# Layer 1's mixture of experts as 22 joined units, its gates applied ahead of the down product

**Profile.** One profiled execution on the slowest core, in us unless ns is written; L12 is line 12 of the kernel. 1 busy time (PEld: TensorE's weight loads), 2 busy tenths in 40 slices (PEclk: granted clock), 3 DMA queues, 4 the chain that ended last, 5 costly groups with the idle time before them and its releaser, 6 DMA issues. The chain is left out here.

```text
span 346.9 us, 7092 instructions; the slowest of 8 cores (343.7 to 346.9 us)
## 1 busy us (share of the span) xinstructions
PE 309.9 (89%) x2488; PEld 246.8 (71%) x2506; DVE 259.9 (75%) x568; ACT 176.3 (51%) x390; POOL 174.1 (50%) x177
## 2 busy tenths in 40 slices
PE   6898799989979988989898989789989899899994
PEld 2576699986778746749798888546655566479994
DVE  3668788894699589975499995666688767469986
ACT  1565677652463658627766534125452355445631
POOL 1199805280453569111434975489824750166850
PEclk9899999999999999999999999999999999999999
DMA  7868601563000093015154000380000000360000
GB/s 175 251 183 250 155 12 47 227 176 105 2 2 1 1 281 143 3 58 217 39 220 154 1 2 0 105 306 2 3 3 0 2 2 2 102 251 13 1 2 30
DMA packets 12094, 30.60 MB, mean 88 GB/s; under 512 B 4118, under 2 KB 7963, under 8 KB 10140
## 3 DMA queue, kind: packets, MB, share of 16 engines
q1 hardware_dynamic: 12060, 30.16, 27.4%
HBM read 29.89 MB, written 0.26 MB: 87 GB/s over the span
## 5 line engine op out<-in xcount | busy, mean ns | idle before, releaser
L129 DVE TENSOR_TENSOR moe_wl<-moe_raw,moe_wh 128x768 fp32r<-128x768 f32 x39 | 42.9, 1105 | 8.0 <-ACT moe_wh L121 8.0
L121 ACT CAST moe_wh<-moe_raw 128x768 fp32r<-128x768 f32 x47 | 39.1, 839 | 6.4 <-PE L1moe_psY L2474 6.4
L2398 POOL TENSOR_TENSOR L1moe_hl<-L1moe_hf,L1moe_hh 128x256 fp32r<-128x256 f32 (+1 forms) x24 | 20.2, 842 | 30.8 <-ACT L1moe_hh L2777 30.3
L1528 ACT ACTIVATE L_pT<-L_psE 128x1024 f32<-128x1024 f32 x20 | 20.5, 1024 | 27.6 <-PE L_psE L1492 27.6
L1507 DVE TENSOR_REDUCE L_mxp<-L_psS 128x8 f32<-128x1024 f32 (+2 forms) x24 | 24.7, 1040 | 6.1 <-PE L_psS L1483 5.9
L547 POOL TENSOR_TENSOR moe_wl<-moe_raw,moe_wh 128x1024 fp32r<-128x1024 f32 x9 | 21.5, 2387 | 10.7 <-ACT moe_wh L537 10.0
L2458 PE MATMUL L1moe_psGU<-L1in_xh,moe_wh 128*128 128x256 f32 (+1 forms) x96 | 20.0, 290 | 4.2 <-issue 2.7
L537 POOL CAST moe_wh<-moe_raw 128x1024 fp32r<-128x1024 f32 x9 | 11.7, 1311 | 19.7 <-PE l_psY L704 19.7
L129 POOL TENSOR_TENSOR moe_wl<-moe_raw,moe_wh 128x768 fp32r<-128x768 f32 x10 | 18.5, 1847 | 2.8 <-DVE L3moe_hl L2398 2.5
L2458 PE MATMUL L1moe_psGU<-L1in_xh,moe_wl 128*128 128x256 f32 (+1 forms) x96 | 19.1, 280 | 0.0
L2458 PE MATMUL L1moe_psGU<-L1in_xl,moe_wh 128*128 128x256 f32 (+1 forms) x96 | 18.9, 280 | 0.0
(11 more groups left out here) (485 smaller groups left out, 1045.4 us busy)
## 6 DMA issues: line engine op xcount, KB each, us to landing
moe_raw<-in_L_pack SPq DMA_DIRECT2D x15, 1152.0 KB, 8.1
moe_raw<-in_L_attn SPq DMA_DIRECT2D x12, 512.0 KB, 6.9
moe_raw<-in_L_pack SPq DMA_DIRECT2D x2, 768.0 KB, 5.6
x<-in_x SPq DMA_DIRECT2D x1, 256.0 KB, 3.4
w_L1q<-in_L_xattn_Wq SPq DMA_DIRECT2D x1, 256.0 KB
w_L1d<-in_L_xattn_Wkv_dca SPq DMA_DIRECT2D x1, 256.0 KB
w_L1o<-in_L_xattn_Wo SPq DMA_DIRECT2D x1, 256.0 KB
w_L2q<-in_L_xattn_Wq SPq DMA_DIRECT2D x1, 256.0 KB
```

Of the source, the lines that this page charges most:

```text
L121: copy(self.c.wh[:, s], self.c.raw[:, s]).then_inc(self.s_hi, 1)
L129: ops.tensor_tensor(self.c.wl[:, s], self.c.raw[:, s], self.c.wh[:, s].bitcast(F32), ALU.subtract).then_inc(self.s_lo, 1)
L1528: nc.scalar.activation(pT[m % 2][:], psE[:], ACT.Exp, scale=SCALE).then_inc(s_ex, 1)
L2398: ops.tensor_tensor(hl[u % SETS][ch][0:rows, :], hf[m % NB][0:rows, :], hh[u % SETS][ch][0:rows, :].bitcast(F32), ALU.subtract).then_inc(s ...
```

**Starting point.**

| what | value |
|---|---|
| time before, median of three runs | 347.35 us (347.24 to 348.45) |
| span of the profiled execution, slowest core (core 4) | 346.9 us |
| spans of the eight cores | 343.7 to 346.9 us |
| mean granted TensorE clock of the cores | 0.995 to 1.000 |
| busy in the whole span: TensorE, VectorE, ScalarE, POOL | 89%, 75%, 51%, 50% |
| layer 1's experts, first gate product to last add into x | 156.0 to 220.0 us |
| first and last product into the down banks | 168.1 and 218.0 us |
| low halves of weights on VectorE, all layers | 39, busy 42.9 us |

**Computes.**

```python
def _moe_forward(x, gate_w, w_gate, w_up, w_down):
    h = x.reshape(T, d)                                   # d = 256, E = 16, K = 6, MOE_D = 176
    scores = jax.nn.softmax((h @ gate_w.T).astype(jnp.float32), axis=-1)
    topk_w, topk_idx = jax.lax.top_k(scores, K)
    cw = jnp.zeros((T, E), jnp.float32)
    cw = cw.at[jnp.arange(T)[:, None], topk_idx].add(topk_w)
    y = jnp.zeros((T, d), x.dtype)
    for e in range(E):
        g = h @ w_gate[e].T
        u = h @ w_up[e].T
        out = jax.nn.silu(g) * u @ w_down[e].T
        y = y + cw[:, e:e + 1].astype(x.dtype) * out
...
x = x + _L1_ffn_ref(_layernorm(x, axis=-1), ...)
x = x + _L2_xattn_ref(_layernorm(x, axis=-1), ctx_1024, ...)
```

**Change tried.** The 16 experts of 176 hidden rows are laid end to end, 2,816 rows, and cut into 22 units of 128 rows; a unit can hold rows of two experts. The gates are applied to the hidden rows: they are split into a high and a low part, transposed to 32 rows over the tokens, and for each unit one product of 128 rows with a selector of zeros and ones, loaded by DMA (128 x 2,816 fp32, on POOL's queue), spreads them over the unit's rows; VectorE multiplies the hidden product by that. All units then add up in two banks, one for each 128 tokens, and x gets one add from each. Gate and up products run four units ahead, the spread two. Layer 1 leaves the common function for one of its own; the query and key preparations of the next attention stand in it at other places. The other layers are as they were.

```diff
-    c.rings = {"L0": MoeWeights(c, "L0", 8, 2), "L1": MoeWeights(c, "L1", 24, 5),
+    c.rings = {"L0": MoeWeights(c, "L0", 8, 2), "L1": MoeWeights(c, "L1", 22, 5),
...
+def joined_moe(c, name, inp, E, TOP, after):
+    nc = c.nc
+    ring = c.rings[name]
+    U = ring.pieces
+    LOOK, NEXT = 4, 2
+    SG, HF, SETS, GU = 4, 6, 3, 4
+    EARLY = 4
+    following = NextAttention(c, after)
+    late = range(inp.ready, B)
+    with ExitStack() as st:
+        sb = lambda n, shape, dt=F32: c.sb(f"{name}moe_{n}", shape, dt, st)
+        ps = lambda n, shape: c.ps(f"{name}moe_{n}", shape, F32, st)
+        S = lambda n: c.sem(f"{name}moe_{n}")
+        xh, xl = inp.xh, inp.xl
...
+        rows = sb("rows", [P, T], F32R)
+        spread = sb("spread", [P, U * P], F32R)
+        sg = [sb(f"sg{p}", [P, T]) for p in range(SG)]
+        hf = [sb(f"hf{p}", [P, T]) for p in range(HF)]
+        hh = [sb(f"hh{p}", [P, T], F32R) for p in range(SETS)]
+        hl = [sb(f"hl{p}", [P, T], F32R) for p in range(SETS)]
+        psGU = [ps(f"psGU{p}", [P, 2, T]) for p in range(GU)]
+        psY = [ps(f"psY{t}", [P, 2, DM]) for t in range(B)]
+        psKV = [ps(f"psKV{b}", [P, 2, DM]) for b in range(B)]
+        turned = [psGU[GU - B + b][:, 0, :] for b in range(B)]
+        logits = [psY[b][:, 0, 0:E] for b in range(B)]
+        gates = [psKV[b][:, 0, :] for b in range(B)]
...
+        def unit_w(ww, u, a, m):
+            o = ring.columns(u).start + a
+            return ww[:, o:o + m]
+        with nc.Block() as block:
+            @block.sync
+            def _(sp):
+                for k in range(ring.SLOTS, -(-ring.pieces // ring.PER_SLOT)):
+                    ring.sp_load(sp, k)
+            @block.tensor
+            def _(pe):
...
+                def gate_up(u):
+                    pe.wait_ge(ring.s_hi, u + 1)
+                    pe.wait_ge(ring.s_lo, u + 1)
+                    wait(pe, s_h, u - GU + 1)
+                    bank = psGU[u % GU]
+                    parts_ = [(k, a, b) for a, b in ((c.wh, xh), (c.wl, xh), (c.wh, xl)) for k in range(KC)]
+                    order = [(half, j) for half in range(2) for j in range(3 * KC)]
+                    if u == 0:
+                        pe.wait_ge(inp.s_xh, B)
+                        order = [(half, j) for js in (range(2 * KC), range(2 * KC, 3 * KC)) for half in range(2) for j in js]
+                    for n, (half, j) in enumerate(order):
+                        if u == 0 and n == 4 * KC:
+                            pe.wait_ge(inp.s_xl, B)
+                        k, a, b = parts_[j]
+                        last = mm(bank[:, half, :], unit_w(a, u, (half * KC + k) * P, P), b[:, k, :],
+                                  start=n == 0 if u == 0 else j == 0, stop=j == len(parts_) - 1, skip_group_check=u == 0)
+                    last.then_inc(s_u, 1)
+                def turn_gates():
+                    pe.wait_ge(s_cw, 1)
+                    pe.wait_ge(s_lc, 1)
+                    for b in range(B):
+                        last = nc.tensor.transpose(psY[0][0:2 * E, 0, b * P:(b + 1) * P], parts[:, b, :].bitcast(F32), c.ident[:])
+                    last.then_inc(s_ct, 1)
+                def spread_gates(u):
+                    pe.wait_ge(s_rows, 1)
+                    pe.wait_ge(s_sel[0 if u < EARLY else 1], 16)
+                    wait(pe, following.s_vc, min(u + 1, B))
+                    wait(pe, s_hs, u - 1)
+                    mm(gates[u % 2], spread[:, u * P:(u + 1) * P], rows[:], start=True, stop=True).then_inc(s_g, 1)
+                def down(u):
+                    if u == 0:
+                        pe.wait_ge(s_lc, B)
+                    pe.wait_ge(s_hh, u + 1)
+                    pe.wait_ge(s_hl, u + 1)
+                    passes = ((hh, c.wh), (hl, c.wh), (hh, c.wl))
+                    for t in range(B):
+                        for k, (a, b) in enumerate(passes):
+                            last = mm(psY[t][:, 0, :], a[u % SETS][:, t * P:(t + 1) * P], unit_w(b, u, 2 * KC * P, DM),
+                                      start=u == k == 0, stop=u == U - 1 and k == 2, skip_group_check=True)
+                        if u == U - 1:
+                            last.then_inc(s_end, 1)
+                    if u < U - 1:
+                        last.then_inc(s_y, 1)
+                gate_up(0)
+                route()
+                gate_up(1)
+                gate_up(2)
+                following.pe_K(pe, psKV[1], 1)
+                for b in range(B):
+                    following.pe_V(pe, psKV[b], b)
+                turn_gates()
+                gate_up(3)
+                for u in range(NEXT):
+                    spread_gates(u)
+                for u in range(U):
+                    if u + LOOK < U:
+                        gate_up(u + LOOK)
+                    if u + NEXT < U:
+                        spread_gates(u + NEXT)
+                    down(u)
+                c.pe_keep_clock(psGU[U % GU][:].rearrange("p b d -> p (b d)"), 5)
+            @block.vector
+            def _(dve):
+                v = nc.vector
...
+                def low(j):
+                    wait(dve, ring.s_lo, j)
+                    ring.low(dve, v, j)
+                def hidden(u):
+                    wait(dve, s_u, u + 1)
+                    wait(dve, s_sg, u + 1)
+                    wait(dve, s_hl, u - HF + 1)
+                    v.tensor_tensor(hf[u % HF][:], sg[u % SG][:], psGU[u % GU][:, 1, :], ALU.mult).then_inc(s_h, 1)
+                def gated(u):
+                    wait(dve, s_g, u + 1)
+                    wait(dve, s_h, u + 1)
+                    a = hf[u % HF][:]
+                    v.tensor_tensor(a, a, gates[u % 2], ALU.mult).then_inc(s_hs, 1)
...
+                low(5)
+                dve.wait_ge(s_lc, B)
+                link(v.tensor_reduce(col[:], lg[:], AX.X, ALU.max))
+                v.tensor_tensor(tmp[:], lg[:], bc(col[:], 2, E), ALU.subtract).then_inc(s_d, 1)
...
+                v.scalar_tensor_tensor(parts[:, :, 0:E], rank[:], float(TOP), val[:], ALU.is_lt, ALU.mult)
+                link(v.scalar_tensor_tensor(cw[:], rank[:], float(TOP), val[:], ALU.is_lt, ALU.mult))
+                v.tensor_tensor(parts[:, :, E:], cw[:], parts[:, :, 0:E].bitcast(F32), ALU.subtract).then_inc(s_cw, 1)
+                for u in range(LOOK - 1):
+                    hidden(u)
+                gated(0)
+                low(6)
+                hidden(LOOK - 1)
+                gated(1)
+                for u in range(U):
+                    if u + LOOK < U:
+                        hidden(u + LOOK)
+                    if u + NEXT < U:
+                        gated(u + NEXT)
+                    if u + 7 < U:
+                        low(u + 7)
+                    if u == 4:
+                        rt.dve_reduce(dve)
+                    if u == 6:
+                        rt.dve_fill(dve)
+                for t in range(B):
+                    dve.wait_ge(s_end, t + 1)
+                    xb = c.x[:, t, :]
+                    v.tensor_tensor(xb, xb, psY[t][:, 0, :], ALU.add).then_inc(s_x, 1)
+            @block.gpsimd
+            def _(pool):
+                nc.gpsimd.memset(cmp_[:], 0.0).then_inc(s_z, 1)
+                for b in late:
+                    inp.pool_rstd(pool, b)
+                for p, s in enumerate((slice(0, EARLY * P), slice(EARLY * P, U * P))):
+                    pool.dma_start(spread[:, s], c.dram["c_gate_spread"][:, s].bitcast(F32R)).then_inc(s_sel[p], 16)
+                nc.gpsimd.memset(rows[:].bitcast(F32), 0.0).then_inc(s_zr, 1)
+                def low(u):
+                    pool.wait_ge(s_hh, u + 1)
+                    wait(pool, s_y, u - SETS + 1)
+                    nc.gpsimd.tensor_tensor(hl[u % SETS][:], hf[u % HF][:], hh[u % SETS][:].bitcast(F32),
+                                            ALU.subtract).then_inc(s_hl, 1)
+                for u in range(NEXT):
+                    low(u)
+                for u in range(U):
+                    if u + NEXT < U:
+                        low(u + NEXT)
+                    if u in (8, 10):
+                        kr.pool_rotate(pool, (u - 8) // 2)
+                    if u in (12, 14):
+                        following.sh.pool_ones(pool, (u - 12) // 2)
+                c.pool_clear(pool)
+            @block.scalar
...
+                act.wait_ge(s_d, 1)
+                nc.scalar.activation(key[:], tmp[:], ACT.Exp).then_inc(s_e, 1)
+                def silu(u):
+                    act.wait_ge(s_u, u + 1)
+                    wait(act, s_h, u - SG + 1)
+                    nc.scalar.activation(sg[u % SG][:], psGU[u % GU][:, 0, :], ACT.Silu).then_inc(s_sg, 1)
+                def high(u):
+                    act.wait_ge(s_hs, u + 1)
+                    wait(act, s_y, u - SETS + 1)
+                    nc.scalar.copy(hh[u % SETS][:], hf[u % HF][:]).then_inc(s_hh, 1)
+                nc.scalar.preload_act_table_set("silu_and_others")
```

(149 more changed lines are left out.)

**Estimate beforehand.** VectorE and TensorE were taken to share the limit in layer 1's experts. Down products ending at 211.2 instead of 218.2 us, plus 1.3 us of tail, gave 8.3 us, less 1 for the selector: 340.0 us, between 336.5 and 345.5.

**Effect.** The edit cost 0.86% of the run time.

| what | before | after |
|---|---|---|
| time, median of five runs | 347.24 us (346.96 to 348.45) | 350.39 us (349.85 to 351.56) |
| span of the profiled execution, slowest core | 346.9 us (core 4) | 348.5 us (core 0) |
| spans of the eight cores | 343.7 to 346.9 us | 347.0 to 348.5 us |
| layer 1's experts on core 0: first gate product | 154.8 us | 154.5 us |
| the same core: first and last product into the down banks | 166.8 and 216.6 us | 165.3 and 220.4 us |

The kernel became slower: after over before is 1.0086, with a 95% interval of 1.006 to 1.011. On core 0 the stage starts 0.3 us earlier and its first down product comes 1.5 us earlier, so the stage itself makes 1.2 us of that; everything is lost between the first and the last down product, 49.8 us before and 55.1 us after.

A forecast was written before the change was run, and what follows sets the result against it.

The forecast's parts named there:

- VectorE and TensorE share the limit, and the change takes 7 us of work from VectorE: Layer 1's experts: both engines bound the stage; VectorE loses 13 and 3 us of work, gains 9 us of gate products.
- A joined unit takes TensorE's 2.2 us, as VectorE needs 2.1 us and POOL 0.84, so that only 2.5 us of idle time stay: Layer 1's units: 19 TensorE products set the pace; 356 products left after the first down product take 41.7 us plus idle.
- The first down product comes at 167 us, in spite of the gates ahead of it: Stage start: logits copied at 158.7 us, softmax, ranks and split end near 163, then transpose to low half until 167.
- The tail gives 1.3 us: Stage end: one add of 0.48 us follows the last product where four took 1.86 us, a gain of 1.3 us.
- 1 us for the 1.4 MB selector beside the weights: Allowance of 1 us taken off the 8.3 us gain, for the selector loaded beside the weights.
- The strongest way to the other side: Multiply, high and low in a row hold each of 18 units to 2.9 us; stage ends 2 us later; slower 0.04.
- A chance of 4%: The forecast's chance that the whole kernel becomes slower, given as 0.04, beside faster 0.90 and within half a per cent 0.06.
- the sum behind 340.0 us: Down products end at 211.2 against 218.2 us, the tail gives 1.3: together 8.3 us, less 1 us for the selector.

**Why the prediction was wrong.**

The main cause: the changed kernel took 350.39 us, 3.15 us more than before, because ScalarE and VectorE wait for each other in a ring, once in each unit while weight pieces are still cast. Hidden product, gate product, high half of the gated rows, cast of the next weight piece and its low half follow one another at 2.90 us a unit, where TensorE's 19 products need 2.2 us. VectorE stood idle for 20.5 us of the stage ahead of low halves. With only the cast moved ahead of the high half on ScalarE, the kernel took 342.25 us; with only the low half of a weight piece made one unit later on VectorE, 342.23 us. Both do all the work of the changed kernel. From its first gate product to the first work behind it, the stage took 64.4 us before, 67.7 us after the change, and 58.0 and 59.9 us with these two edits, the same on all eight cores within 0.1 us.

Point by point:

- *VectorE and TensorE share the limit, and the change takes 7 us of work from VectorE.* The work fell by more than forecast. In the span VectorE's busy time went from 259.9 to 249.5 us on the profiled cores, as the weights' low halves also became shorter, 1,052 ns on average instead of 1,185, and the hidden and gate products took 0.41 us each. It decided nothing: between the first and the last down product VectorE was busy for 30.6 of 55.1 us.
- *A joined unit takes TensorE's 2.2 us, as VectorE needs 2.1 us and POOL 0.84, so that only 2.5 us of idle time stay.* This is the step that failed. The pace was taken as the largest of the engines' sums, and the order within each engine was not followed from one to the other. The ring's sum is 2.90 us, and its fifteen low halves began 3.15 us apart on average (the first at 168.13 and the last at 212.20 us), with the rotation tables on VectorE and POOL's key rotation on top. So TensorE's 355 products, 41.5 us at 0.117 us each, took 55.1 us: 13.6 us of idle time where 2.5 were forecast. With the cast moved the unit took 2.25 us, as forecast, and those products 45.8 us.
- *The first down product comes at 167 us, in spite of the gates ahead of it.* Right: on the same core it came 10.8 us after the stage's first gate product, where it was 12.0 us before, 1.2 us earlier against 1.1 us forecast. The chain of softmax and ranks ahead of it did not delay it.
- *The tail gives 1.3 us.* Mis-sized. From the start of the last down product to the next stage's first statistics it was 2.6 us before (216.6 to 219.20 us) and is 1.7 us after (220.40 to 222.14 us). Two adds instead of four end sooner, but then five filler products on TensorE end last. With the cast moved and these fillers left out, the gap behind the last add was 0.39 instead of 1.00 us.
- *1 us for the 1.4 MB selector beside the weights.* Not seen, though no run left the load out. Its larger part took 10.5 us to land, and no spread product waited for anything for longer than 0.8 us; with the high half taken from ungated rows, which cuts the ring, and the selector still loaded, the kernel took 338.73 us.
- *The strongest way to the other side: multiply, high and low in a row, with low halves stretched to 1.6 us, hold a unit to 2.9 us, 349 us.* The figure is right and the way is not. POOL's low half is not in the ring, the weights' low halves took 0.96 us in most units, and the cast, which closes the ring, was not named. Running the gates and halves three units ahead, which would have helped that way, left 349.88 us. That 349 us was near the result is luck. A chance of 4% was too small for a kernel that puts a new product between two engines that already pass work to and fro.

That the gate product, and not the joining of the experts, closes the ring was shown by cutting its link: with the high half taken from ungated rows, made two units earlier, and all instructions in the changed kernel's order, the kernel took 338.73 us and the stage 55.3 us; its output lacks the gates. In the kernel before, the gates were applied in the add into x, so the high half followed the hidden product without a second product of VectorE between them.

Even with the ring open the sum behind 340.0 us does not come out in full. With the cast moved the stage is 6.4 us shorter than before, where 7.3 us were forecast, and 8.3 without the microsecond for the selector. Between the first and the last down product TensorE is idle for 4.3 us, by products at 0.117 us, where 2.5 were forecast; POOL makes part of it, as it rotates keys ahead of a low half. The tail gives 0.9 us instead of 1.3. The rest of the way to 342.25 us is made outside the stage: in three of the runs with the cast moved one core lagged 2.0 to 2.9 us behind the middle of the cores, and the one without such a core took 340.05 us.

The Trainium skill, in "PSUM — Partial Sum Buffer", section "Engine vs sequencer instructions", says that the queues of ScalarE, VectorE and GpSimd are strict first-in first-out. The trace agrees: ScalarE idled for 1.48 us ahead of the high half in a unit while the cast behind it could have run, as it did, with no wait, when it was moved ahead.

**What to carry to other kernels.**

Take the pace of a software pipeline from its rings, not from the busiest engine: write down each engine's order within one unit, follow every wait across engines back to the instruction it began at, and add up the starts. A piece of work that hangs on nothing recent (here a weight's cast) belongs ahead of the one that waits for a fresh product, or one unit further back at its consumer. When a row of the profile shows two engines idle for the same share of each unit and each waits for the other, look for a ring: here opening it at either end took 9.7 or 7.8 us off the stage, and a look-ahead of three instead of two took off 0.4 us. And compare a stage by its own length on each core where the slowest core's time scatters by more than the effect.

**What the runs showed of the hardware.**

VectorE and POOL slow each other; in the pairs looked at, the instruction that started second took longer. VectorE's low half of a weight piece took 0.96 us by itself and 1.48 to 1.49 us in the changed kernel when it started at 193.19 and 199.79 us, 0.06 us behind the first step of POOL's key rotation; POOL's low half of hidden rows took 0.74 us in the changed kernel, where it ran while VectorE stood idle, and 1.02 us with the cast moved, where it started about 0.5 us behind a low half of VectorE that still took 0.96 us. The Trainium skill, in "SBUF — State Buffer", section "SBUF: two separate sides", says that when VectorE's instruction has two SBUF inputs and GpSimd's reads SBUF, the one that starts first holds a shared pair of ports for the whole instruction and the other stands still. The trace agrees in that the second one grew, by 0.5 and 0.3 us.

The granted clock of TensorE stayed at 1.00 on core 0 in every window of the stage after, from 153 to 230 us, though its row of products broke for up to 0.9 us in most units. On core 4 of the same execution it was 0.97 from 153 to 212 us, and the stage took 67.7 us there too; what made the difference in the clock was not looked into.
